# Zeros of the last two sums written by GpSimd ahead of the first rows, and the split of the shared experts one turn sooner

## The chip, the cores and the metric

The kernel runs on one core of one Trainium2 chip. The metric is the device time of one execution in microseconds, as the median over several runs. Work within the core is shared out over TensorE (PE), VectorE (DVE), ScalarE (ACT), GpSimd (POOL) and SyncE (SP), which issues nearly all the transfers. Engines run side by side and wait for one another on semaphores.

## What is computed

The reference is one block of a transformer with adaptive layer norm: attention over 16 sequences of 256 rows of width 128, then a mixture of experts over all 4096 rows (64 experts of inner width 64, the 6 best of the 4 best groups of 8, and 2 shared experts that every row uses).

```python
mod = (silu(c) @ wmod).reshape(16, 6, 1, 128)
sa, ca, ga, sb, cb, gb = (mod[:, k] for k in range(6))      # ga, gb: kept away from 0
h = layernorm(x) * (1 + ca) + sa
x = x + ga * causal_attention(h, Wq, Wk, Wv)
h = layernorm(x) * (1 + cb) + sb
shared = (silu(h @ sg_w.T) * (h @ su_w.T)) @ sd_w.T
scores = sigmoid(h @ gate_w.T) + gate_bias                  # 64 experts in 8 groups
comb = top6_of_top4_groups(scores), normalised              # weights of the experts of a row
routed = sum_e comb[:, e] * ((silu(h @ eg_w[e].T) * (h @ eu_w[e].T)) @ ed_w[e].T)
x = x + gb * (shared + routed)
```

## The kernel before, in words

The 4096 rows are 8 chunks of 512 rows (4 tiles of 128 rows, 2 sequences). The order on every engine is written out by hand. The first stage, up to about 97 us, goes over the chunks in turns i = 0, 1, 2, ...: all engines work on several chunks at once, each at another step. The second stage takes pairs of experts pass by pass over the 8 chunks, the pair of shared experts first, and ends with rows gathered for rarely chosen experts and the output.

The order of DVE in turn i of the first stage (the loop at the end of the kernel text) is: the residual of chunk i-1 (L1543, which writes x_all and waits for PE's attention output), the row maxima of the scores of chunk i in two halves (L1530, each waits for PE's scores and is waited for by ACT's exponentials, L886) with the statistics of chunk i-1 between them, their mean, variance and epsilon (L1505, L1513, L1514), then the place where the diff acts, then from turn 3 on steps 0 to 2 of the routing of chunk i-3 (L1561, L1565, L1569), the inverses of the sums of chunk i (L1536, waits for ACT's exponentials of chunk i), the normalised rows of chunk i+2 (L1521, which PE transposes in turn i+1, L1112), statistics and variance of chunk i+3. Steps 5 to 10 of the routing of a chunk follow in the next turn, between the steps named first.

At the place of the diff two things are done once in turn 3. The last two of the 8 chunks of the sum `acc` (128x1024) are set to zero (L1906), since the shared experts write the first six chunks and later passes add to all of them. The first row of these zeros also serves as the pad row of a table in HBM: SP waits for `acc_zero` late in its loop (L520). And the weights of the shared experts, `gu_raw[0]`, are split into a high part, `gu_hi[0]` (a cast, L1908), and what is left of it, `gu_lo[0]` (`split_low`, a subtraction, L1639). They are used from the second stage on. They come by four transfers that SP issues behind the loads of x (L474, L476), on the semaphore `shared_in`.

POOL writes constants first (L649 to L680), then waits for DVE's first variance and takes the power -0.5 of it (`deviation`, L685). In turn i it splits the rows of chunk i-2 (`split_rows`, L693 and L695, behind ACT's h2T), scales the value weights for chunk i+1 (L706), takes the inverse deviation of the second norm of chunk i-1 with its shift (L685, L688), on which ACT's normalised rows wait (L859), and the inverse deviation of the first norm of chunk i+3.

Of the kernel before, what the change touches and what calls it, by code (L numbers as in the profile page):

```python
# [38 lines left out]
CT = 512  # L39
# [38 lines left out]
FP32_STEPS = NC_ - 2  # L78
# [12 lines left out]
def build(nc, x, cT, wmod, wqT, wkT, wv, gate_wT, gate_bias, w_gu, w_down, ga_dram, comb_dram, mod_dram, tab, x2_dram,  # L91
          rare_dram, out):
    with ExitStack() as ctx:
        def sb(name, shape, dt=F32):
            return ctx.enter_context(nc.sbuf_tensor(name, shape, dt))

        def sem(name):
            return ctx.enter_context(nc.semaphore(name))
# [142 lines left out]
        acc = sb("acc", [P, TOKENS])  # L241
# [93 lines left out]
        acc_zero = sem("acc_zero")  # L335
# [102 lines left out]
        def tiles(c):  # L438
            return slice(TPC * c, TPC * (c + 1))
# [201 lines left out]
        def _(pool):  # L641
# [40 lines left out]
            def deviation(k, c):  # L682

                pool.wait_ge(var_done[k], c + 1)
                nc.gpsimd.tensor_tensor(rstd[k][:], veps[k][:], half_neg[:], ALU.pow).then_inc(rstd_done[k], 1)  # L685
                if k == 1:
                    pool.wait_ge(rstd_done[1], c + 1)
                    nc.gpsimd.tensor_tensor(shift[:], neg_mean[:], rstd[1][:], ALU.mult).then_inc(shift_done, 1)  # L688
# [38 lines left out]
            def mark_chosen(c):  # L727

                pool.wait_ge(comb_done, c + 1)
                nc.gpsimd.tensor_scalar(chosen[:, tiles(c), :], comb[c % 2][:], 0.0, None, ALU.is_gt).then_inc(mask_done, 1)  # L730

            deviation(0, 0)
            deviation(0, 1)
            gate_values(0)
# [741 lines left out]
        def _(dve):  # L1476
            v = nc.vector
# [14 lines left out]
            def sum_stats(k, c):  # L1492

                if k == 0:
                    dve.wait_ge(x_in[c], 16)
                else:
                    dve.wait_ge(x2_done, c + 1)
                for t in range(TPC):
                    ins = v.bn_stats(stats[k][:, t, :], x_all[:, TPC * c + t, :])  # L1499
                ins.then_inc(stats_done[k], 1)  # L1500

            def mean_variance(k, c):
                dve.wait_ge(stats_done[k], c + 1)
                for t in range(TPC):
                    ins = v.bn_aggr(mv[k][:, t, :], stats[k][:, t, :])  # L1505
                ins.then_inc(mean_done[k], 1)

            def variance_eps(k, c):
                dve.wait_ge(mean_done[k], c + 1)
                if k == 1:  # L1510
                    wait(dve, xn_done[1], c)
                if k == 1:
                    v.tensor_scalar(neg_mean[:], mv[1][:, :, 0], -1.0, None, ALU.mult)  # L1513
                v.tensor_scalar(veps[k][:], mv[k][:, :, 1], EPS, None, ALU.add).then_inc(var_done[k], 1)  # L1514

            def normalised_rows(c):

                dve.wait_ge(rstd_done[0], c + 1)
                wait(dve, xnT_done[0], c)
                for t in range(TPC):  # L1520
                    ins = v.tensor_scalar(xn[0][:, t, :], x_all[:, TPC * c + t, :], mv[0][:, t, 0:1],  # L1521
                                          rstd[0][:, t:t + 1], ALU.subtract, ALU.mult)
                ins.then_inc(xn_done[0], 1)

            def maxima(c, q):

                dve.wait_ge(s_mm, BPC * c + q + 1)
                wait(dve, probs_done, BPC * (c - 1) + q + 1)
                for r, w in enumerate((slice(0, P), slice(P, SW))):
                    ins = v.tensor_reduce(neg_max[:, 2 * q + r:2 * q + r + 1], attn_ps[q][:, w], AX_X, ALU.max,  # L1530
                                          negate=True)
                ins.then_inc(max_done, 1)

            def sum_inverses(c):
                dve.wait_ge(probs_done, BPC * (c + 1))
                v.reciprocal(rsum[:], sums[:]).then_inc(rsum_done, 1)  # L1536

            def residual(c):

                dve.wait_ge(rsum_done, c + 1)  # L1540
                dve.wait_ge(o_mm, c + 1)
                for t in range(TPC):
                    ins = v.scalar_tensor_tensor(out=x_all[:, TPC * c + t, :], in0=o_ps[:, t * D:(t + 1) * D],  # L1543
                                                 scalar=rsum[:, t:t + 1], in1=x_all[:, TPC * c + t, :],
                                                 op0=ALU.mult, op1=ALU.add)
                ins.then_inc(x2_done, 1)
# [89 lines left out]
            def split_low(u, n):  # L1636

                dve.wait_ge(pair_high, NC_ * (n + 1))
                v.tensor_tensor(gu_lo[u][:], gu_raw[u][:], gu_hi[u][:], ALU.subtract).then_inc(pair_split, NC_)  # L1639
# [205 lines left out]
            def common_early():  # L1845

                dve.wait_ge(count_mm, FIRST_CHUNKS)
                ranked(v.tensor_reduce(count_f[:], first_ps.rearrange("p (t e) -> p e t", t=TPC), AX_X, ALU.add))
                after_rank()
                ranked(v.scalar_tensor_tensor(out=below[:], in0=count_f[0:E, :], scalar=1.0, in1=ident[0:E, 0:E],  # L1850
                                              op0=ALU.mult, op1=ALU.mult, accum_out=count_f_e[:]))
                after_rank()
                v.tensor_scalar(act[:, 0:1], count_f_e[:], float(MOST), None, ALU.is_gt).then_inc(act_done, 1)

            def place_early():

                dve.wait_ge(pos_mm, 1)
                v.tensor_scalar(base[:], count_ps1, float(FIRST), None, ALU.max)
                link(v.tensor_copy(pos[:, 0:1], place_ps1))
                v.tensor_scalar(onehot[:], place_no[0:E, :], pos[:, 0:1], act[:, 0:1], ALU.is_equal,  # L1860
                                ALU.mult).then_inc(onehot_done, 1)

            def name_early():

                dve.wait_ge(list_mm, 1)
                v.tensor_scalar(first_pairs[:], list_ps1, float(E), None, ALU.add).then_inc(pair_known, 1)

            for i in range(NC_ + 3):


                a, e, b, f, d = i + 3, i + 2, i - 1, i - 3, i - 4
                has_i, has_a, has_e, has_b, has_r, has_d = (0 <= k < NC_ for k in (i, a, e, b, f, d))
                if has_b:
                    residual(b)
                if has_d:
                    route(d, 5)
                if has_i:
                    maxima(i, 0)
                if has_d:
                    route(d, 6)  # L1880
                if has_b:
                    sum_stats(1, b)
                if i == NC_ + 1:
                    place_early()
                if has_d:
                    route(d, 7)
                if has_i:
                    maxima(i, 1)
                if has_d:
                    route(d, 8)  # L1890
                if has_b:
                    mean_variance(1, b)
                if has_d:
                    route(d, 9)
                if has_b:
                    variance_eps(1, b)
                if has_d:
                    route(d, 10)
                if i == NC_:
                    common_early()  # L1900
                if i == 0:
                    dve.wait_ge(weights_in, 16 * 3)
                    v.tensor_scalar(bias_half[:], bias_sb[:], 0.5, None, ALU.add).then_inc(bias_ready, 1)
                if i == 3:

                    v.memset(acc[:, FP32_STEPS * CT:], 0.0).then_inc(acc_zero, 1)  # L1906
                    dve.wait_ge(shared_in, 16 * 4)
                    v.tensor_copy(gu_hi[0][:], gu_raw[0][:]).then_inc(pair_high, NC_)  # L1908
                    split_low(0, 0)
                if has_r:  # L1910
                    route(f, 0)
                if has_r:
                    route(f, 1)
                if has_r:
                    route(f, 2)
                if has_i:
                    sum_inverses(i)
                if has_e:
                    normalised_rows(e)
                if has_r:  # L1920
                    route(f, 3)
                if has_a:
                    sum_stats(0, a)
                if has_r:
                    route(f, 4)
                if i == NC_ + 1:
                    name_early()
                if has_a:
                    mean_variance(0, a)
                if has_a:  # L1930
                    variance_eps(0, a)
# [158 lines left out]
```

## Time and profile before

| | us |
|---|---|
| runs before | 305.7 median (304.73, 305.7, 305.81) |
| the profiled execution | 306.28 |
| its span in the trace | 304.5 |
| busy PE / DVE / POOL / ACT | 273.1 / 234.7 / 182.8 / 143.8 |

The span is the time from the first to the last instruction of the trace, and the 1.8 us by which the execution is longer lie around it. Busy shares are means over stages with different limits, so a share tells little on one place: what is late there is told by the idle time ahead of an instruction and by the chain of waits. The granted clock of TensorE was 0.98 of full speed as a mean.

### The profile page before, as it was taken

Reading aid. Unit: us, or ns where it says so; the run is one execution under the profiler, and the core shown is the slowest. Engines: PE = TensorE matmul, PEld = TensorE weight load, DVE = VectorE, ACT = ScalarE, POOL = GpSimd, SP = SyncE. Lnnn points to the kernel's source line nnn. Section 1 sums busy time; section 2 is a strip of 40 time slices with the busy share of each in tenths; the row PEclk is TensorE's granted clock in tenths of the full one; section 3 lists DMA queues with packets and bytes.
Section 4 is the critical chain, followed back from the end, with each engine's and each line's share of the span. In section 5 each row is a group of like instructions: output and inputs, shape, how many; then the busy total and the mean of one; then the engine's idle time right before and its main releaser. Section 6 shows DMA issues by size and latency. Waiting matters only on the chain.

```text
span 304.5 us, 5258 instructions
## 1 busy us (share of the span) xinstructions
PE 273.1 (90%) x1343; PEld 194.9 (64%) x1343; DVE 234.7 (77%) x783; ACT 143.8 (47%) x333; POOL 182.8 (60%) x202
## 2 busy tenths in 40 slices
PE   8879998699889799999999999597999999998993
PEld 4447887589776466666666665264878656654661
DVE  3658789999889998879587765866999942875686
ACT  1256887667789666322324223123656523324450
POOL 4233356755867796556455779714877744698440
PEclk9999999989999999999999999969999999999998
DMA  5192985486999557699709645499917992000776
GB/s 156 24 314 52 228 235 147 145 231 166 167 204 197 141 108 169 186 231 206 155 3 226 129 121 142 129 225 234 196 35 196 215 228 56 9 17 26 201 189 173
DMA packets 50637, 47.29 MB, mean 155 GB/s; under 512 B 15264, under 2 KB 46528, under 8 KB 48688
## 3 DMA queue, kind: packets, MB, share of 16 engines
q1 hardware_dynamic: 49744, 43.75, 61.1%
q0 software_dynamic: 784, 2.98, 3.3%
q10 hardware_dynamic: 80, 0.23, 0.3%
q8 instruction: 11, 0.18, 0.3%
q14 instruction: 18, 0.15, 0.2%
HBM read 35.36 MB, written 17.88 MB: 175 GB/s over the span
## 4 chain that ended last, share of the span: by engine, by line
PE 33%; DVE 20%; POOL 17%; issue 14%; ACT 9%; DMA 3%; ACTq 1%; DVEq 1%; SPq 0%; POOLq 0%
POOL weighted L773 8%; PE bank L1244 7%; PE bank L1225 4%; PE bank L1227 4%; PE bank L1226 4%; DVE hidden L1647 3%; DMA x_all<-x 3%; ACT hid_hi L939 2%; ACT probs L886 2%; POOL x_dram L818 2%; POOL x_all L803 2%; PE bank L1169 2%; DVE stats L1499 2%; POOL hidden L713 1%; DVE x_all L1738 1%
## 5 line engine op out<-in xcount | busy, mean ns | idle before, releaser
L773 POOL TENSOR_TENSOR weighted<-silu,comb_b 128x512 f32<-128x512 f32 x63 | 82.1, 1304 | 52.2 <-ACT silu L922 51.8
L922 ACT ACTIVATE silu<-bank 128x512 f32<-128x512 f32 x71 | 42.4, 598 | 74.5 <-PE bank L1227 65.1
L1225 PE MATMUL bank<-h_hi,gu_lo 128*128 128x512 f32 x144 | 74.2, 515 | 1.0 <-DVE hidden L1647 0.5
L1647 DVE TENSOR_TENSOR hidden<-bank,weighted 128x512 f32<-128x512 f32 x63 | 43.1, 685 | 33.3 <-POOL weighted L773 33.3
L1227 PE MATMUL bank<-h_hi,gu_hi 128*128 128x512 f32 x144 | 57.3, 398 | 0.0
L1226 PE MATMUL bank<-h_lo,gu_hi 128*128 128x512 f32 x144 | 57.1, 396 | 0.0
L1659 DVE TENSOR_TENSOR acc<-bank,acc 128x512 f32<-128x512 f32 x58 | 39.3, 678 | 0.0
L1225 PEld LDWEIGHTS bank<-h_hi,gu_lo 128*128 128x128 f32 x144 | 27.4, 190 | 15.4 <-issue 9.6
L1226 PEld LDWEIGHTS bank<-h_lo,gu_hi 128*128 128x128 f32 x144 | 27.4, 191 | 12.6 <-issue 8.6
L685 POOL TENSOR_TENSOR rstd<-var_eps,half_neg 128x4 f32<-128x4 f32 x16 | 17.2, 1076 | 26.6 <-DVE var_eps L1514 26.4
L1244 PE MATMUL bank<-hidden,wd_full 128*128 128x512 f32 x60 | 32.1, 617 | 0.0
L1227 PEld LDWEIGHTS bank<-h_hi,gu_hi 128*128 128x128 f32 x144 | 27.3, 190 | 6.3
L1652 DVE TENSOR_TENSOR hid_lo<-hidden,hid_hi 128x512 fp32r<-128x512 f32 x18 | 15.5, 860 | 6.7 <-ACT hid_hi L939 5.3
L939 ACT CAST hid_hi<-hidden 128x512 fp32r<-128x512 f32 x18 | 11.2, 621 | 12.1 <-DVE hidden L1647 10.5
L1244 PE MATMUL bank<-hidden,wd_raw 128*128 128x512 f32 x30 | 15.5, 598 | 1.4 <-DVE acc L1659 1.4
L1499 DVE BATCH_NORM_STATS2 stats<-x_all 128x6 f32<-128x128 f32 x64 | 13.8, 277 | 3.8 <-DMA x_all<-x 3.7
L886 ACT ACTIVATE probs<-bank,neg_max 128x128 f32<-128x128 f32 (+1 forms) x32 | 13.1, 424 | 6.0 <-DVE neg_max L1530 6.0
L849 ACT ACTIVATE hT_both<-bank,modT 128x256 f32<-128x256 f32 x16 | 8.1, 559 | 15.5 <-PE bank L1112 15.5
L859 ACT ACTIVATE xn_both<-x_all,shift,rstd 128x128 f32<-128x128 f32 x32 | 13.3, 498 | 2.3 <-POOL shift L688 2.3
L1244 PEld LDWEIGHTS bank<-hidden,wd_full 128*128 128x128 f32 x60 | 11.2, 194 | 4.3 <-DVE acc L1659 2.1
L693 POOL CAST h_hi<-h2T 128x512 fp32r<-128x512 f32 x8 | 5.1, 635 | 13.9 <-ACT h2T L849 13.9
L1521 DVE TENSOR_SCALAR xn_both<-x_all,mean_var,rstd 128x128 f32<-128x128 f32 x32 | 11.0, 405 | 2.4 <-POOL rstd L685 2.4
(305 smaller groups left out, 576.4 us busy)
## 6 DMA issues: line engine op xcount, KB each, us to landing
comb_b<-comb_dram SPq DMA_DIRECT2D x30, 512.0 KB, 8.3
tab<-mod_dram SPq DMA_DIRECT2D x16, 384.0 KB, 7.3
x_all<-x SPq DMA_DIRECT2D x8, 256.0 KB, 6.7
tab<-x_all SPq DMA_DIRECT2D x8, 256.0 KB, 3.1
x_dram<-x_all SPq DMA_DIRECT2D x8, 256.0 KB, 3.5
tab<-xn_both SPq DMA_DIRECT2D x8, 256.0 KB, 3.7
x_all<-x_dram SPq DMA_DIRECT2D x8, 256.0 KB, 5.1
out<-x_all SPq DMA_DIRECT2D x7, 256.0 KB, 2.4
```

Source lines behind the costliest of these rows:

```text
L685: nc.gpsimd.tensor_tensor(rstd[k][:], veps[k][:], half_neg[:], ALU.pow).then_inc(rstd_done[k], 1)
L773: nc.gpsimd.tensor_tensor(weighted[c % 2][:], silu[c % 2][:], comb_b[u][:, chunk_cols(c)], ALU.mult).then_inc(weighted_done, 1)
L886: ins = nc.scalar.activation(probs[:, q, w], attn_ps[q][:, w], ACT.Exp, bias=neg_max[:, 2 * q + r:2 * q + r + 1], accum_out=sums[:, 2 * q ...
L922: nc.scalar.activation(silu[c % 2][:], gate_ps[c % 2][:], ACT.Silu).then_inc(silu_done, 1)
L939: nc.scalar.copy(hid_hi[c % 2][:], hidden[c % 2][:]).then_inc(high_done, 1)
L1225: nc.tensor.matmul(dst[:], gu_lo[u][:, half, :], hi, start=True, stop=False)
L1226: nc.tensor.matmul(dst[:], gu_hi[u][:, half, :], lo, start=False, stop=False)
L1227: nc.tensor.matmul(dst[:], gu_hi[u][:, half, :], hi, start=False, stop=True).then_inc(done, 1)
L1244: nc.tensor.matmul(out_ps[c % 2][:], wd[:], hidden[c % 2][:], start=True, stop=True).then_inc(down_mm, 1)
L1499: ins = v.bn_stats(stats[k][:, t, :], x_all[:, TPC * c + t, :])
L1647: v.tensor_tensor(hidden[c % 2][:], up_bank(c, ups)[:], weighted[c % 2][:], ALU.mult).then_inc(hidden_done, 1)
L1659: v.tensor_tensor(a, out_ps[c % 2][:], a, ALU.add).then_inc(acc_done, 1)
```

## The change

The zeros of the last two chunks of `acc` are written by GpSimd, behind its constants and ahead of its first `deviation`, in place of DVE in turn 3. The wait for the shared weights, the cast and the subtraction stand in DVE's turn 2 in place of turn 3.

```diff
@@ the program of GpSimd
                 nc.gpsimd.tensor_scalar(chosen[:, tiles(c), :], comb[c % 2][:], 0.0, None, ALU.is_gt).then_inc(mask_done, 1)
 
+            nc.gpsimd.memset(acc[:, FP32_STEPS * CT:], 0.0).then_inc(acc_zero, 1)
             deviation(0, 0)
             deviation(0, 1)
             gate_values(0)
@@ the loop of turns of DVE
                 if i == 0:
                     dve.wait_ge(weights_in, 16 * 3)
                     v.tensor_scalar(bias_half[:], bias_sb[:], 0.5, None, ALU.add).then_inc(bias_ready, 1)
-                if i == 3:
-
-                    v.memset(acc[:, FP32_STEPS * CT:], 0.0).then_inc(acc_zero, 1)
+                if i == 2:
                     dve.wait_ge(shared_in, 16 * 4)
                     v.tensor_copy(gu_hi[0][:], gu_raw[0][:]).then_inc(pair_high, NC_)
                     split_low(0, 0)
```

On DVE in turns 2 and 3, before: the variance of chunk 1 (end of the first half of turn 2) stands directly ahead of the inverses of the sums, and the three instructions stand in turn 3 ahead of the routing of chunk 0.

```order
L1514 TENSOR_SCALAR var_eps<-mean_var 128x4
L1536 RECIPROCAL rsum<-sums 128x4
L1521 TENSOR_SCALAR xn_both<-x_all,mean_var,rstd 128x128 x4
...
L1513 TENSOR_SCALAR neg_mean<-mean_var 128x4
L1514 TENSOR_SCALAR var_eps<-mean_var 128x4
L1906 MEMSET acc 128x1024
L1908 CAST gu_hi<-gu_raw 128x256
L1639 TENSOR_TENSOR gu_lo<-gu_raw,gu_hi 128x256
L1561 SCALAR_TENSOR_TENSOR routing<-routing,bias_half 128x256
```

The same places on DVE after (lines of the changed kernel are one higher up to the place of the diff, and one lower at it):

```order
L1515 TENSOR_SCALAR var_eps<-mean_var 128x4
L1907 CAST gu_hi<-gu_raw 128x256
L1640 TENSOR_TENSOR gu_lo<-gu_raw,gu_hi 128x256
L1537 RECIPROCAL rsum<-sums 128x4
L1522 TENSOR_SCALAR xn_both<-x_all,mean_var,rstd 128x128 x4
...
L1514 TENSOR_SCALAR neg_mean<-mean_var 128x4
L1515 TENSOR_SCALAR var_eps<-mean_var 128x4
L1562 SCALAR_TENSOR_TENSOR routing<-routing,bias_half 128x256
```

The cast and the subtraction have moved ahead of the inverses of turn 2, and in turn 3 the routing follows directly on the variance.

On POOL, after, behind the constants and ahead of the first power of -0.5 (before, L680 is followed directly by L685):

```order
L677 IOTA loop_start 1x15
L679 MEMSET zeros 128x32
L680 MEMSET half_neg 128x4
L732 MEMSET acc 128x1024
L685 TENSOR_TENSOR rstd<-var_eps,half_neg 128x4 x2
L706 TENSOR_TENSOR wv_g<-wv_sb,ga_all 128x256
```

One instruction is added to POOL, and nothing else on it moves.

## Rows read from the trace of the kernel before

**Rows 1.** Chain of waits, turns 3 and 4: start us, us, what.

```profile
45.31 0.91 DVE acc L1906
...
56.54 0.54 DVE neg_max L1530 x2
57.10 0.74 ACT probs L886 x3
```

**Rows 2.** Timeline of DVE, turn 3 to turn 4: start, us, line, op, idle before.

```profile
43.98 0.62 DVE L1530 TENSOR_REDUCE neg_max<-bank 128x1 f32<-128x128 f32 x2 [0.59 <-PE bank L1150]
...
46.14 0.23 DVE L1908 CAST gu_hi<-gu_raw 128x256 fp32r<-128x256 f32 x1
46.47 1.30 DVE L1639 TENSOR_TENSOR gu_lo<-gu_raw,gu_hi 128x256 fp32r<-128x256 f32 x1
47.70 0.95 DVE L1561 SCALAR_TENSOR_TENSOR routing<-routing,bias_half 128x256 f32<-128x256 f32 x1
...
52.47 1.13 DVE L1543 SCALAR_TENSOR_TENSOR x_all<-bank,rsum,x_all 128x128 f32<-128x128 f32 x4
...
57.71 0.39 DVE L1561 SCALAR_TENSOR_TENSOR routing<-routing,bias_half 128x256 f32<-128x256 f32 x1
```

**Rows 3.** Timeline of POOL: constants, turn 2 and turn 3.

```profile
1.04 0.20 POOL L650 MEMSET causal<- 128x128 f32 x1
...
7.19 1.05 POOL L685 TENSOR_TENSOR rstd<-var_eps,half_neg 128x4 f32<-128x4 f32 x1 [3.07 <-DVE var_eps L1514]
...
36.64 1.27 POOL L695 TENSOR_TENSOR h_lo<-h2T,h_hi 128x512 fp32r<-128x512 f32 x1
37.87 0.73 POOL L706 TENSOR_TENSOR wv_g<-wv_sb,ga_all 128x256 f32<-128x256 f32 x1
...
45.11 2.38 POOL L695 TENSOR_TENSOR h_lo<-h2T,h_hi 128x512 fp32r<-128x512 f32 x1
47.45 0.92 POOL L706 TENSOR_TENSOR wv_g<-wv_sb,ga_all 128x256 f32<-128x256 f32 x1
```

**Rows 4.** Timeline of DVE, turn 2.

```profile
36.52 0.16 DVE L1514 TENSOR_SCALAR var_eps<-mean_var 128x4 f32<-128x4 f32 x1
37.53 0.18 DVE L1536 RECIPROCAL rsum<-sums 128x4 f32<-128x4 f32 x1 [0.84 <-ACT probs L886]
37.62 1.57 DVE L1521 TENSOR_SCALAR xn_both<-x_all,mean_var,rstd 128x128 f32<-128x128 f32 x4
...
40.94 1.13 DVE L1543 SCALAR_TENSOR_TENSOR x_all<-bank,rsum,x_all 128x128 f32<-128x128 f32 x4 [0.35 <-PE bank L1172]
```

**Rows 5.** Timeline of ACT, turns 2 to 4.

```profile
39.87 1.65 ACT L859 ACTIVATE xn_both<-x_all,shift,rstd 128x128 f32<-128x128 f32 x4 [0.38 <-POOL shift L688]
...
49.93 1.65 ACT L859 ACTIVATE xn_both<-x_all,shift,rstd 128x128 f32<-128x128 f32 x4 [1.96 <-POOL shift L688]
```

**Rows 6.** Timeline of PE, turns 3 to 5.

```profile
41.79 1.04 PE L1112 MATMUL bank<-ident,xn_both 128*128 128x128 f32 x8
...
50.75 0.63 PE L1112 MATMUL bank<-ident,xn_both 128*128 128x128 f32 x4 [0.33 <-DVE xn_both L1521]
51.73 0.63 PE L1112 MATMUL bank<-ident,xn_both 128*128 128x128 f32 x4 [0.35 <-ACT xn_both L859]
...
58.07 0.55 PE L1157 MATMUL bank<-ident,probs 128*128 128x128 f32 x3 [1.62 <-ACT probs L886]
59.78 0.46 PE L1169 MATMUL bank<-v_both,probsT 128*128 128x128 f32 x2 [1.16 <-ACT probsT L895]
```

**Rows 7.** Busy time by stretch: us, PE, PEld, DVE, ACT, POOL, granted clock, DMA.

```profile
60.70:64.20 3.50, 3.50 (x20) 3.50 (x20) 3.47 (x25) 0.84 (x3) 1.38 (x3) 0.55 0.80 260
...
120.00:180.00 60.00, 59.83 (x248) 39.02 (x247) 46.83 (x95) 17.54 (x35) 36.40 (x33) 1.00 0.69 153
```

**Rows 8.** Timeline of DVE, turn 5.

```profile
67.65 0.92 DVE L1589 TENSOR_SCALAR wsum<-wsum 128x4 f32<-128x4 f32 x1
```

**Rows 9.** Timeline of SP: the last transfer of the shared experts' weights.

```profile
22.01 0.61 SPq L476 DMA_DIRECT2D wd_shared<-w_down  x1
```

## The prediction

> **What bounds the kernel now.** I read the chain of waits first, over the first stage, since the change acts only there. Up to 43.98 us it runs over PE and ACT, and comes to DVE with the second half of the row maxima of turn 3. From there to 57.10 us it stays on DVE, instruction by instruction, until ACT's exponentials of chunk 4 take it over: the memset begins 1.3 us into this stretch [rows 1, 2]. Next the timeline of DVE in turns 2 to 4. In turn 3 it waits 0.59 us for PE's scores and then no more until the maxima of turn 4 [rows 2]; in turn 2 it has two gaps, 0.84 us ahead of the inverses and 0.35 us ahead of the residual [rows 4]. So the place that is cleared is the bound, and the place that takes the work has some room. Then POOL beside them, since the durations there are not those of free instructions [rows 3], and ACT and PE, to see who would be late next [rows 5, 6]. Later on PE is busy for 59.83 of 60 us between 120 and 180 us [rows 7]. It follows the first stage, so what the first stage gives up early moves all behind it, while nothing is made shorter there.
>
> **The memset on GpSimd.** POOL starts its first power at 7.19 us after 3.07 us of idle time, so it has ended its constants at 4.12; DVE's variance ends that wait. The trace has no memset of 1024 columns on POOL. Of 128 columns it took 0.20 us, so the bounds are 0.2 us (no growth) and 8 x 0.20 = 1.6 us, both under 3.07 [rows 3]. DVE took 0.91 us for the same zeros [rows 1]; I take about 1.0, and its price on the path is 0. The cover would be gone only with a memset of over 3 us. SP's wait for the zeros is met long before.
>
> **The memset off DVE, and the split out of turn 3.** The three instructions begin at 45.31 and the routing behind them at 47.70 [rows 1, 2]. In the 2.39 us between, DVE does nothing else. How much comes back depends on POOL. The step of routing took 0.95 us at 47.70, but 0.39 us at 57.71; it ended at 48.65, which is 0.28 us behind POOL's wv_g (47.45 + 0.92 = 48.37) [rows 2, 3]. The subtraction took 1.30 us and ended at 47.77, again 0.28 us behind POOL's h_lo (45.11 + 2.38 = 47.49). Both read two operands in SBUF, and both look held until POOL's instruction was over. In the changed kernel the routing would be ready at about 45.2 us, 0.1 us behind the start of h_lo. The h_lo of turn 2 took 1.27 us, that of turn 3 took 2.38 [rows 3], and the extra 1.11 us is close to the 0.91 + 0.23 us of memset and cast [rows 1, 2], which are then gone. So h_lo ends at 45.11 + 1.27 = 46.38 and the routing at 46.38 + 0.28 = 46.66 in place of 48.65: 1.99 us sooner. The upper bound is the case in which DVE comes first: 45.31 + 0.39 = 45.70, or 2.95 us sooner. The lower bound of this step alone is a routing held as long again by wv_g, 46.38 + 0.73 + 0.28 = 47.39, 1.26 us sooner. I take 1.99, for it has both durations from rows of the same pair of instructions.
>
> The Trainium skill, page "SBUF — State Buffer", section "Who interferes with whom", says that a VectorE instruction with two SBUF inputs and a GpSimd instruction that reads SBUF exclude each other, the later one waiting for the whole of the first; by it the gain is the 1.99 us too, and the two holds of 0.28 us agree. The same section says that a memset on VectorE, having no SBUF input, does not contend; by that rule the memset's going would give POOL nothing, h_lo would have been lengthened by other things, and could end later than 46.38. The row of 2.38 us speaks against it.
>
> **What is late next in turns 3 and 4.** With 1.99 us less, the normalised rows of chunk 5 (they end 1.96 us behind the routing now) are ready at about 48.6 us. PE wants them only when its scores are issued, 0.33 us before 50.75, so DVE is no longer waited for there. The second group of transposes waits for ACT's L859, and this for POOL's shift, 1.96 us at 49.93 [rows 5, 6]. POOL's part becomes 1.11 us shorter at h_lo and 0.19 at wv_g [rows 3], so ACT starts at about 48.6 and is through at 50.3. PE then does both groups without a gap, and is 1.0 us ahead of now at the second half of the scores of turn 4 (about 51.2 to 52.3 in place of 52.2 to 53.3). DVE wants these scores at 56.54 - 1.99 = 54.5 us, long behind. The residual of chunk 3 moves from 52.47 to 50.5; PE's output for it is issued ahead of the scores that end before 50.4 (50.75 - 0.33), so it is there [rows 2, 6]. So DVE stays the bound to the end of turn 4, and the exponentials of chunk 4 start 1.99 us sooner, at 55.1 [rows 1, 2].
>
> **The split in turn 2.** DVE is free at 36.68. The cast comes 0.1 us behind the start of POOL's h_lo (36.64 to 37.91), and the trace does not show a cast in such a place. The bounds: not held, cast and subtraction end at about 38.2 us (the subtraction held by h_lo alone, 37.91 + 0.28); held twice, the cast to 38.1 and the subtraction, by wv_g (37.87 + 0.73), to 38.9 [rows 3, 4]. The inverses then start at 38.2 to 38.9 in place of 37.53, 0.7 to 1.4 us late. Of this the normalised rows give back about 0.4, as their 1.57 us holds a wait for the end of h_lo [rows 4], and the gap of 0.35 us ahead of the residual takes its share. What is left is 0 to 0.65 us at the residual of chunk 2. Behind it stands the gap of 0.59 us ahead of the second maxima of turn 3 [rows 2], which ends by PE's scores, and these don't depend on the residual. So 0 to 0.1 us gets through, and it falls on DVE at 45.2, where the routing has to wait for h_lo in any case. POOL is the other side: if cast and subtraction push it, up to 0.23 + 0.42 = 0.65 us (a two-input instruction of this size took 0.39 free), ACT's normalised rows of chunk 1, which wait for it for 0.38 us now, are late by as much [rows 5]. They end at 39.87 + 1.65 = 41.52, and PE takes them as the second half of eight transposes from 41.79 on, at about 42.2 [rows 6], so 0.7 us are free and nothing comes of that. The weights themselves are no wait: the last of their transfers is issued by 22.6 us, 14 us ahead [rows 9]. I charge 0.1 us for the whole of turn 2; upper bound 0.7 us, if POOL is pushed as much as in turn 3.
>
> **Sum.** -1.99 + 0.1 = -1.9 us. The profiled execution of 306.28 us would take 304.4. It lies 0.6 us over the median of the runs, 305.7 us, so the median to expect is **303.8 us**.
>
> **Rivals.**
> *TensorE's clock.* In turn 4 PE waits 1.62 and 1.16 us, and 0.33 and 0.35 before [rows 6]. Behind these waits the granted clock is 0.55 as a mean over 3.5 us, most of it at 1.2 in place of 2.4 GHz, PE being busy all the time [rows 7]. The change takes away the two small waits and about 0.9 us of the 1.62, so that the clock may stay up. The 3.5 us would hold 1.6 us less. DVE, which is busy for 3.47 of the 3.50 us, lets little of it through, but ACT's h2T and POOL's h_lo of the next turn come sooner and no longer meet DVE's small instruction at 67.65, 0.92 us [rows 8] where others on 4 columns take 0.16 [rows 4]: a further 0.3 to 1.3 us, and the median is 302.5 to 303.5. For it: PE's work comes closer together. Against it: the 1.16 us wait stays as it is.
> *The gain is half absorbed.* If POOL is pushed in turn 2 as it was in turn 3, by 1.1 us, its shift of chunk 1 is late enough to pass PE's 0.7 us of room, and turn 3 starts 0.4 to 0.7 us late; or the instructions behind turn 4 meet POOL's at other moments, each hold costing DVE up to 0.8 us (0.92 against 0.16). Then 0.3 to 1.5 us remain, and the median is 304.2 to 305.4. For it: the row of 2.38 us. Against: in turn 3 most of that came from the memset.
> *Slower.* The same clock, the other way: PE's pieces fall otherwise in time, and the clock goes down at a place where PE is on the chain. Each us at half clock costs 0.45 us on the rate of rows 7; 4.2 us more of low clock eat the 1.9 us, and from 7.6 us on the kernel is slower by over 0.5%. Two to three more falls like the one at 60.7 would do, giving about 307.9 us (9 us x 0.45 = 4.1 us on 303.8). Against it: PE's work is denser and not thinner, and the later stretch of 60 us stands at 1.00 without a gap [rows 7].
> *The change does nothing* would need a slack behind turn 4. The chain of rows 1 leaves none on DVE; I count this with the second rival.
>
> **How the numbers follow.** The forecast, 303.2 to 304.1 us, has 0.50; the clock that stays up 0.14; the half gain (or none) 0.30; slower 0.06. A change of under 0.5% (1.5 us) can't be told from none by a measurement of this kernel, so faster is 0.50 + 0.14 = 0.64, same 0.30, slower 0.06. The range of 8 in 10 goes from 302.5, the lower end of the first rival, to 305.2, most of the way through the half gain; the likeliest case alone has 303.2 to 304.1.
>
> **What would show it.** Right: on POOL a memset of about 1.0 us between 4.1 and 5.3 and the first power still at 7.19; on DVE the routing of chunk 0 directly behind the variance at 45.2, ending near 46.7; POOL's h_lo of turn 3 back at about 1.3 us; ACT's exponentials of chunk 4, second half, at about 55.1; the maxima of turn 3 still waiting for PE at about 43.98. Wrong: a wait for the transfers of the shared weights in turn 2; an h_lo of turn 2 over 2 us with an ACT wait for the shift over 1 us; a granted clock under 1.00 at new places; or a chain that comes to turn 5 less than 1.5 us sooner.

## The result, and the profile after

The changed kernel took 302.36 us as the median of 4 runs (301.65 to 302.53), the kernel before 305.75 (304.73 to 307.01, 4 runs on the same chip): a ratio of 0.9877, 95% interval 0.9844 to 0.9911. A second set (e0 below, 6 and 11 runs) gave 301.80 against 305.60, 0.9865 (0.9832 to 0.9899). The gain is 3.4 to 3.8 us. I had forecast 1.9 us, a median of 303.8 and a range whose lower end was 302.5; the sign was right, the size was not.

| | before | after |
|---|---|---|
| profiled execution | 306.28 | 301.65 |
| its span | 304.5 | 299.8 |
| busy PE / DVE / POOL / ACT | 273.1 / 234.7 / 182.8 / 143.8 | 269.3 / 232.9 / 182.3 / 143.7 |
| mean granted clock | 0.98 | 0.99 |

The timeline of POOL and DVE after, in the order of time: the zeros, and turn 2, where the split now stands (columns as in [rows 2]).

```profile
4.16 0.95 POOL L732 MEMSET acc<- 128x1024 f32 x1
7.02 1.05 POOL L685 TENSOR_TENSOR rstd<-var_eps,half_neg 128x4 f32<-128x4 f32 x1 [1.91 <-DVE var_eps L1515]
...
36.14 0.29 DVE L1907 CAST gu_hi<-gu_raw 128x256 fp32r<-128x256 f32 x1
36.18 1.37 POOL L695 TENSOR_TENSOR h_lo<-h2T,h_hi 128x512 fp32r<-128x512 f32 x1
36.53 1.31 DVE L1640 TENSOR_TENSOR gu_lo<-gu_raw,gu_hi 128x256 fp32r<-128x256 f32 x1
37.76 0.17 DVE L1537 RECIPROCAL rsum<-sums 128x4 f32<-128x4 f32 x1
...
40.58 1.13 DVE L1544 SCALAR_TENSOR_TENSOR x_all<-bank,rsum,x_all 128x128 f32<-128x128 f32 x4
```

POOL still waits 1.91 us for DVE behind the zeros. In turn 2 both gaps of [rows 4] are used up, and the residual starts only 0.08 us later than it did (40.94 before, 40.58 here, in an execution that is 0.44 us ahead since its loads). Below, an instruction of DVE is called held where it takes longer than it does elsewhere while one of POOL is under way.

Turn 3 and the end of turn 4, the answer to [rows 2, 3], again by time:

```profile
43.52 0.62 DVE L1531 TENSOR_REDUCE neg_max<-bank 128x1 f32<-128x128 f32 x2 [0.51 <-PE bank L1151]
44.61 0.42 DVE L1562 SCALAR_TENSOR_TENSOR routing<-routing,bias_half 128x256 f32<-128x256 f32 x1
44.65 1.51 POOL L695 TENSOR_TENSOR h_lo<-h2T,h_hi 128x512 fp32r<-128x512 f32 x1
45.90 1.54 DVE L1522 TENSOR_SCALAR xn_both<-x_all,mean_var,rstd 128x128 f32<-128x128 f32 x4
...
53.94 0.37 ACT L887 ACTIVATE probs<-bank,neg_max 128x128 f32<-128x128 f32 x1 [0.76 <-DVE neg_max L1531]
54.35 0.73 POOL L706 TENSOR_TENSOR wv_g<-wv_sb,ga_all 128x256 f32<-128x256 f32 x1
54.40 0.70 DVE L1515 TENSOR_SCALAR var_eps<-mean_var 128x4 f32<-128x4 f32 x1
```

The routing starts 0.04 us ahead of POOL's h_lo and is not held; h_lo takes 1.51 us, between the 1.27 forecast and the 2.38 of before. The normalised rows and, in turn 4, the variance are held instead: 1.54 us where they took 1.09 in this turn before, 0.70 where 0.16 to 0.17 is usual. The same two in before:

```profile
49.52 1.09 DVE L1521 TENSOR_SCALAR xn_both<-x_all,mean_var,rstd 128x128 f32<-128x128 f32 x4
...
57.55 0.16 DVE L1514 TENSOR_SCALAR var_eps<-mean_var 128x4 f32<-128x4 f32 x1
```

The last reading is the clock. Busy time and granted clock by stretch (columns as in [rows 7]), in before:

```profile
197.00:203.80 6.80, 5.19 (x13) 3.42 (x14) 4.38 (x8) 1.69 (x3) 1.27 (x1) 0.50 1.02 230
```

and in after:

```profile
60.40:63.90 3.50, 2.92 (x21) 2.28 (x19) 3.50 (x21) 2.71 (x8) 3.42 (x4) 1.00 0.88 262
...
195.10:198.50 3.40, 3.40 (x11) 2.81 (x10) 1.15 (x3) 1.69 (x3) 0.71 (x1) 0.50 0.98 210
198.50:205.00 6.50, 5.47 (x23) 3.50 (x22) 4.46 (x8) 2.08 (x4) 2.56 (x3) 1.00 1.08 224
```

The low stretch of [rows 7] is gone, and a later one, of which I had no row, has gone from 6.8 to 3.4 us. Between them PE is at full clock. A third stands in about the last 2 us of both spans, where PE has no more work, and costs nothing. What PE did ahead of turn 5, after:

```profile
54.44 1.01 PE L1158 MATMUL bank<-ident,probs 128*128 128x128 f32 x6
56.67 0.46 PE L1170 MATMUL bank<-v_both,probsT 128*128 128x128 f32 x2 [1.21 <-ACT probsT L896]
```

Of the four waits of [rows 6] only the last is left, 1.21 us here.

**Where the difference between the two traces comes from.** The two executions differ by 4.6 us, of which 0.44 are the lead since the loads. I compared the start of the same DVE instruction in both traces at five places, and took off the lead that each execution had at the statistics of chunk 2 (17.89 us before), where nothing but the loads differs. This table holds all kernels of this study; "gain" is how much sooner than in the trace of before the instruction starts.

| kernel | routing of chunk 0, 47.70 | end of turn 4 (L1591, 57.62) | the same in turn 5, 69.16 | first L1659 of the second stage, 122.24 | L1652 at 208.07 | end of span |
|---|---|---|---|---|---|---|
| after | 2.64 | 2.16 | 3.29 | 3.25 | 4.17 | 4.19 |
| e0 after again | 2.65 | 2.16 | 3.30 | 3.27 | 4.19 | 4.20 |
| e1 zeros only | 1.02 | 1.02 | 2.16 | 2.13 | 2.70 | 2.72 |
| e2 split only | 1.57 | 1.70 | 2.79 | 2.75 | 3.72 | 3.76 |
| e3 memset ahead of routing | 2.37 | 2.04 | 3.14 | 3.12 | 3.99 | 4.05 |
| e4 before, clock up in turn 5 | 0.01 | 0.01 | 1.11 | 1.09 | 1.53 | 1.55 |
| e5 split on GpSimd | 2.64 | 2.15 | 3.40 | 3.23 | 4.35 | 4.37 |
| e6 reduction ahead of routing | 2.31 | 1.98 | 3.09 | 3.07 | 4.17 | 4.52 |
| e8 combine later | 2.63 | 2.14 | 3.07 | 3.05 | 4.48 | 4.48 |
| e9 after, clock up late | 2.65 | 2.16 | 3.29 | 3.24 | 5.47 | 5.49 |
| e10 e6, clock up twice | 2.30 | 1.96 | 3.06 | 3.02 | 5.31 | 5.64 |
| e11 before, clock up twice | 0.01 | 0.02 | 1.12 | 1.07 | 3.33 | 3.31 |
| e12 e5, clock up twice | 2.64 | 2.14 | 3.40 | 3.20 | 5.38 | 5.41 |

After: 2.16 us are there by the end of turn 4 (2.64 at the start of the routing, less the net of the later holds), 1.13 more come in turn 5 and 0.9 more around 200 us. Between turn 5 and 122 us, and from 208 us to the end, nothing changes by more than 0.05 us in this row.

### The profile page after: what moved, and what is told of

It reads as the page before. It is cut to its first block, busy times and chain, and to the rows that moved or that the text cites. A ratio compares the mean times of both kernels' runs of the same rounds, so it can differ in the third digit from the quotient of the medians.

```text
span 299.8 us, 5257 instructions
## 1 busy us (share of the span) xinstructions
PE 269.3 (90%) x1343; PEld 192.6 (64%) x1343; DVE 232.9 (78%) x782; ACT 143.7 (48%) x333; POOL 182.3 (61%) x203
## 4 chain that ended last, share of the span: by engine, by line
PE 31%; DVE 24%; POOL 17%; issue 14%; ACT 9%; DMA 3%; ACTq 1%; DVEq 1%; SPq 0%; POOLq 0%
POOL weighted L774 8%; PE bank L1245 6%; PE bank L1226 5%; PE bank L1228 4%; PE bank L1227 4%; DVE hidden L1648 3%; DMA x_all<-x 3%; ACT hid_hi L940 3%; ACT probs L887 2%; POOL x_dram L819 2%; DVE stats L1500 2%; POOL x_all L804 2%; DVE xn_both L1522 1%; DVE neg_max L1531 1%; DVE x_all L1544 1%
## 5 line engine op out<-in xcount | busy, mean ns | idle before, releaser
L1245 PE MATMUL bank<-hidden,wd_full 128*128 128x512 f32 x60 | 31.4, 605 | 0.0
L685 POOL TENSOR_TENSOR rstd<-var_eps,half_neg 128x4 f32<-128x4 f32 x16 | 17.0, 1063 | 23.7 <-DVE var_eps L1515 23.5
```

The source lines that it names most:

```text
L1245: nc.tensor.matmul(out_ps[c % 2][:], wd[:], hidden[c % 2][:], start=True, stop=True).then_inc(down_mm, 1)
```

## The experiments

My theory behind the result: DVE gives back 2.2 us, and the rest is TensorE's clock, which the denser work keeps up in turn 5. The rival: the hold of the routing, which I had got wrong, makes the difference, and the clock costs nothing on a chain that runs over DVE.

**One part at a time.** e1 has the memset on GpSimd alone, e2 the split in turn 2 alone:

```diff
# e1
+            nc.gpsimd.memset(acc[:, FP32_STEPS * CT:], 0.0).then_inc(acc_zero, 1)
             deviation(0, 0)
...
                 if i == 3:
-                    v.memset(acc[:, FP32_STEPS * CT:], 0.0).then_inc(acc_zero, 1)
# e2
                 if i == 3:
                     v.memset(acc[:, FP32_STEPS * CT:], 0.0).then_inc(acc_zero, 1)
+                if i == 2:
                     dve.wait_ge(shared_in, 16 * 4)
```

> The kernel before, with the zeros on GpSimd alone; the split stays in DVE's turn 3. Theory (DVE's turn 3 is the bound and every us that leaves it comes back): the memset's 0.91 us go, and the cast, now next behind the variance, may meet POOL's h_lo. If the two-input subtraction is held to the end of h_lo as before, the routing of chunk 0 starts about 1.1 us sooner than 47.70, as h_lo is no longer lengthened by the memset. Total 0.9 to 1.3 us below the kernel before. Rival (the gain of 3.4 us comes mostly from the split, the memset being no contender for POOL): h_lo still takes over 2 us and the total is at most 0.5 us below. Where TensorE's low clock of turn 5 (60.4 to 63.9 us in the trace of before) is gone, 0.5 to 1.1 us more.

> The kernel before, with the split alone moved to DVE's turn 2; the zeros stay on DVE in turn 3. Theory: cast and subtraction leave turn 3 (1.56 us from the start of the cast to that of the routing) and also the hold of 0.56 us of the routing by wv_g may go, so 1.5 to 2.1 us below the kernel before, plus 0.5 to 1.1 us where the low clock of turn 5 goes. On POOL the h_lo of turn 3 tells whether a DVE memset holds it: by theory it takes 1.3 + 0.9 = 2.2 us, by the rival (a memset does not contend) 1.3 to 1.4. Rival for the total: the two parts are not additive, since the clock falls or stays as a whole; then this run alone has nearly all 3.4 us.

e1 took 304.22 us (12 runs; ratio 0.9961, 0.9935 to 0.9987), e2 302.57 (6 runs; 0.9907, 0.9876 to 0.9937), before 305.72 beside both. In their traces, POOL's h_lo of turn 3 and DVE's instructions around it; e1:

```profile
45.00 0.29 DVE L1907 CAST gu_hi<-gu_raw 128x256 fp32r<-128x256 f32 x1
45.40 1.30 DVE L1640 TENSOR_TENSOR gu_lo<-gu_raw,gu_hi 128x256 fp32r<-128x256 f32 x1
46.62 0.95 DVE L1562 SCALAR_TENSOR_TENSOR routing<-routing,bias_half 128x256 f32<-128x256 f32 x1
...
45.04 1.38 POOL L695 TENSOR_TENSOR h_lo<-h2T,h_hi 128x512 fp32r<-128x512 f32 x1
```

and e2:

```profile
45.21 0.91 DVE L1905 MEMSET acc<- 128x1024 f32 x1 [0.15 <-issue]
46.04 0.36 DVE L1561 SCALAR_TENSOR_TENSOR routing<-routing,bias_half 128x256 f32<-128x256 f32 x1
...
45.00 2.53 POOL L695 TENSOR_TENSOR h_lo<-h2T,h_hi 128x512 fp32r<-128x512 f32 x1
```

Without the memset h_lo takes 1.38 us, with it 2.53 (1.51 in the changed kernel): the memset pushes POOL by about its own length, 0.91 us, though it started 0.2 us behind h_lo. Over the undisturbed 1.27 us, the 2.53 are 1.26 more, and memset and routing together last 0.91 + 0.36 = 1.27. The Trainium skill, page "SBUF — State Buffer", section "Who interferes with whom", says that a VectorE instruction with at most one SBUF input, outside its 2-port modes, does not contend with GpSimd, and a memset has no input; here it did, and the measurement decides. The parts give 1.02 and 1.70 us by the end of turn 4, and together not the sum but 2.16: the changed kernel meets the hold of 0.54 us at turn 4's variance, which neither part meets (0.16 us in both traces). In both profiled executions the low stretch of turn 5 was gone. In e1 only PE's two small waits of turn 4 had gone; the 1.62 and 1.16 us were still there. I had expected 0.9 to 1.3 us from e1, and 0.5 to 1.1 more with that stretch gone; it gained 1.50 us as a median over executions of both kinds, and 0.96 at equal clock (the row of 0.979 to 0.981 in the table further down).

**Who is held.** e3 and e6 put one instruction ahead of the routing of chunk 0, so that it comes behind the start of h_lo:

```diff
+                if i == 3:
+                    v.memset(spare[:], 0.0)                                       # e3, 128x256
+                    v.tensor_reduce(spare[:], x_all[:, 0:2, :], AX_X, ALU.max)    # e6, in its place
                 if has_r:
                     route(f, 0)
```

> The changed kernel with one more memset of 128x256 (about 0.27 us) on DVE in turn 3, directly ahead of the routing of chunk 0, into a buffer of its own. It makes the routing start behind POOL's h_lo (44.65 us) where it starts 0.04 us ahead of it in the changed kernel. Theory (who comes first holds the other for the whole instruction; this is what my sum had wrong): the routing takes about 1.2 us in place of 0.42, ends near 46.0 in place of 45.03, and chunk 4's second exponentials start about 0.6 to 1.0 us later than 53.94 (the normalised rows then no longer meet wv_g, 1.09 in place of 1.54). Total 0.5 to 1.0 us above the changed kernel. Rival (order does not matter): only 0.27 us or less above it.

> The changed kernel with one reduction more (maximum of 128x256 of x_all into a buffer of its own, about 0.35 us, one SBUF operand) on DVE directly ahead of the routing of chunk 0. The memset of the first trial of this kind itself pushed POOL (h_lo 1.72 us) and the routing behind it was not held (0.36 us). Theory A (a reduction leaves the port to POOL, so h_lo is under way and holds the two-operand routing to its end): h_lo 1.3 us, routing 1.1 to 1.3 us long, total 0.4 to 1.0 us above the changed kernel. Theory B (an instruction that stands queued on DVE directly behind another is never held, only one that has had a semaphore to wait for): routing 0.4 us, h_lo 1.6 to 1.7, and only 0.35 us or less above it.

e3 took 302.89 us, e6 301.38 (6 runs each), where the changed kernel took 301.80 beside e6 (e3 ran on another chip, where before took 305.72). The trace of e3:

```profile
45.08 0.27 DVE L1911 MEMSET spare<- 128x256 f32 x1
45.27 0.36 DVE L1563 SCALAR_TENSOR_TENSOR routing<-routing,bias_half 128x256 f32<-128x256 f32 x1
...
45.04 1.72 POOL L696 TENSOR_TENSOR h_lo<-h2T,h_hi 128x512 fp32r<-128x512 f32 x1
```

and of e6, with turn 4's variance:

```profile
44.80 0.41 DVE L1911 TENSOR_REDUCE spare<-x_all 128x2 f32<-128x256 f32 x1
45.13 1.27 DVE L1563 SCALAR_TENSOR_TENSOR routing<-routing,bias_half 128x256 f32<-128x256 f32 x1
...
47.27 1.11 DVE L1523 TENSOR_SCALAR xn_both<-x_all,mean_var,rstd 128x128 f32<-128x128 f32 x4
55.31 0.16 DVE L1516 TENSOR_SCALAR var_eps<-mean_var 128x4 f32<-128x4 f32 x1
...
44.84 1.27 POOL L696 TENSOR_TENSOR h_lo<-h2T,h_hi 128x512 fp32r<-128x512 f32 x1
```

e3 missed what it was made for: the memset itself pushed POOL, and the routing behind it was free. Its time, 1.1 us above the changed kernel, is near the 0.5 to 1.0 expected, but not by the mechanism expected, and its trace ends only 0.15 us behind. e6 did it. The routing is held: it takes 1.27 us and ends 0.29 us behind h_lo, which keeps its 1.27, as theory A has it. But its price did not follow: the normalised rows (1.11 for 1.54) and turn 4's variance (0.16 for 0.70) are no longer held, and at the end of turn 4 e6 is 1.98 us ahead, with an instruction more, where the changed kernel is 2.16 ahead. In this stage a hold avoided at one place is mostly paid at the next. The rival theory, that the order of these two decides the size of the gain, falls. Nor is e6's lower time a gain of turn 3: the table has it level with the changed kernel at 208 us (4.17 and 4.19), and what it gains comes behind that (see e10).

**TensorE's clock.** e4 is the kernel before with matmuls on zeros in the waits of turn 5 alone:

```diff
                 for q in range(BPC):
+                    if c == 4:
+                        pe.wait_ge(x2_done, c)
+                        keep_warm(5 * q)
                     pe.wait_ge(probs_done, BPC * c + q + 1)
...
+                wait(pe, x2_done, c)
+                if c == 4:
+                    keep_warm(4)
                 pe.wait_ge(v_done, c + 1)
-                wait(pe, x2_done, c)
```

> The kernel before with 9 matmuls on zeros more on TensorE, 5 in its wait of 1.62 us for the second exponentials of chunk 4 and 4 in the wait of 1.16 us behind it; nothing reads their result. Theory: the clock stays at full speed from 60.4 to 63.9 us, and of the 1.75 us that PE gets back there, turn 5 hands on what the changed kernel shows between its turns 4 and 5, 2.60 to 3.74 us ahead, that is 0.5 to 1.1 us; total 0.5 to 1.1 us below the kernel before. Rival (DVE is the bound of turn 5 and PE's low clock costs nothing): within 0.3 us of the kernel before.

e4 took 304.74 us (12 runs; 0.9976, 0.9955 to 0.9998), 0.98 below before, as theory has it. The stretch of [rows 7], in e4:

```profile
60.70:64.20 3.50, 3.50 (x34) 3.50 (x33) 3.47 (x24) 2.10 (x6) 1.38 (x2) 1.00 0.79 259
```

With the same busy time on DVE and POOL (3.47 and 1.38 us) PE gets through 34 matmuls in place of 20. The table has 0.01 us for e4 at the end of turn 4 and 1.11 at that of turn 5. The rival falls: the low stretch costs 1.1 us, in a turn in which DVE is busy for 3.47 of 3.50 us. DVE is on the chain there too, but two of its small instructions take far longer in before than their work: 0.92 us at 67.65 [rows 8] and 0.70 us at 68.55. DVE and POOL there, in before:

```profile
68.55 0.70 DVE L1514 TENSOR_SCALAR var_eps<-mean_var 128x4 f32<-128x4 f32 x1
69.16 0.16 DVE L1591 RECIPROCAL wsum<-wsum 128x4 f32<-128x4 f32 x1
...
67.27 1.27 POOL L695 TENSOR_TENSOR h_lo<-h2T,h_hi 128x512 fp32r<-128x512 f32 x1
68.50 0.73 POOL L706 TENSOR_TENSOR wv_g<-wv_sb,ga_all 128x256 f32<-128x256 f32 x1
```

and in e11, which starts turn 5 with before (0.02 us apart) and has PE's clock up:

```profile
67.66 0.14 DVE L1596 TENSOR_SCALAR wsum<-wsum 128x4 f32<-128x4 f32 x1
68.00 0.16 DVE L1521 TENSOR_SCALAR var_eps<-mean_var 128x4 f32<-128x4 f32 x1
68.07 0.17 DVE L1598 RECIPROCAL wsum<-wsum 128x4 f32<-128x4 f32 x1
...
65.64 1.26 POOL L695 TENSOR_TENSOR h_lo<-h2T,h_hi 128x512 fp32r<-128x512 f32 x1
66.87 0.72 POOL L706 TENSOR_TENSOR wv_g<-wv_sb,ga_all 128x256 f32<-128x256 f32 x1
```

The same two take 0.14 and 0.16 us, and the reciprocal behind them starts at 68.07 where before has it at 69.16. The whole 1.1 us falls within them, since both traces begin them at the same time (67.65 and 67.66). In before each ends within 0.03 us of one of POOL's (68.57 and 68.54, 69.25 and 69.23); in e11 POOL's two are 1.63 us sooner and over before DVE comes to its own. That POOL's work, which PE's slowness makes late, holds them is my reading of these ends; no run took POOL's work away there.

e9 does the same for the late stretch, in PE's wait of 4.37 us ahead of it, and e11 is before with both; e10 and e12 are candidates with both:

```diff
                 if stage == 3 and c == 6:
-                    pe.wait_ge(rare_h, 1)
                     pe.wait_ge(rare_combT_done, 1)
+                    for _ in range(16):
+                        nc.tensor.matmul(rare_ps[:], warm[:, 0:P], warm[:], start=True, stop=True)
+                    pe.wait_ge(rare_h, 1)
```

> The changed kernel with 16 matmuls on zeros more on TensorE in its wait of 4.37 us (190.9 to 195.3 us) ahead of the low clock near 195 us; nothing reads their result. Theory: that low stretch, 3.4 us long in the executions with a mean clock of 0.991 (301.67 us) and twice that in those of 0.986 (302.52), is what is left of the scatter between executions, and each 3.4 us of it costs 0.85 us. It goes, the mean clock is 0.996 in all executions, and the time is 300.8 to 301.0 us, with less scatter. Rival: the chain there runs over DVE and the transfers, and the low clock costs nothing; 301.7 us in all executions.

> The kernel before with the 9 matmuls in turn 5 and the 16 ahead of the low clock near 197 us. With the clock up in both, the difference to the changed kernel with its clock up is what DVE gave back, free of the clock. Theory: 2.5 us, as between the executions of equal mean clock (304.21 and 301.67), of which the trace shows 2.16 at the end of turn 4; so 303.3 to 303.5 us here against 300.8 to 301.0. Rival: most of the change is clock, and the difference is under 1.5 us.

e9 took 300.68 us (5 runs; 0.9848, 0.9824 to 0.9872), e11 302.91 (6 runs; 0.9924, 0.9899 to 0.995), before 305.68 beside them. Both came out lower than expected, by 0.1 and 0.4 us. The wait and the stretch in the changed kernel (e0) and in e9. e0:

```profile
195.29 0.84 PE L1267 MATMUL bank<-ident,x_all 128*128 128x128 f32 x4 [4.37 <-DVE x_all L1743]
...
195.00:205.00 10.00, 9.00 (x32) 6.33 (x32) 5.73 (x10) 3.76 (x7) 2.86 (x3) 0.83 1.07 223
```

e9:

```profile
195.00 0.66 PE L1267 MATMUL bank<-ident,x_all 128*128 128x128 f32 x4 [0.93 <-DVE x_all L1745]
...
195.00:205.00 10.00, 8.71 (x38) 6.29 (x39) 7.03 (x11) 3.77 (x7) 4.25 (x3) 1.00 1.04 232
```

e11 is the run that settles the size. With the clock up in both, the change is worth 302.91 - 300.68 = 2.23 us, near the 2.16 of the traces and my 1.9. The other 1.2 to 1.6 us of the 3.4 to 3.8 are clock: in before it costs 305.68 - 302.91 = 2.8 us, in after 301.80 - 300.68 = 1.1 (these two on different chips).

The executions without a trace fit this. Their mean granted clock falls into steps, and the time goes with it (medians; before: the 34 runs beside e0 to e8; after: 10 runs):

| mean clock | before | after | e1 | e2 | e4 |
|---|---|---|---|---|---|
| 0.990 to 0.992 | 8 runs, 304.21 | 7 runs, 301.67 | 2, 303.06 | 2, 302.19 | 5, 304.25 |
| 0.984 to 0.987 | 2 runs, 304.63 | 3 runs, 302.52 | 3, 303.44 | 4, 302.79 | 7, 304.99 |
| 0.979 to 0.981 | 19 runs, 305.84 | none | 7, 304.88 | none | none |
| 0.975 to 0.976 | 5 runs, 307.12 | none | none | none | none |

The traces tell what a step is: at 0.990 to 0.991 (after, e0, e2) there is the late stretch of 3.4 us alone, at 0.986 (e1, e4) that of 6.8 us alone, at 0.980 (before) both it and the one of turn 5. For the executions without a trace this is inferred from the clock. At the upper step the kernels differ by 2.54 us. Most executions of before stand at 0.981 or below, none of after, e2 or e4, but 7 of 12 of e1, in whose trace PE's wait of 1.62 us is still there. So the median of before is one of a mixture, and what moved it by more than DVE's part is that the mixture changed.

**The split's place, and two candidates.** e5 takes the split off DVE altogether, e8 tries to spare DVE the hold of the normalised rows in turns 4 and 5:

```diff
# e5, POOL's turn 1; DVE's four lines at i == 2 go
+                if i == 1:
+                    pool.wait_ge(shared_in, 16 * 4)
+                    nc.gpsimd.tensor_copy(gu_hi[0][:], gu_raw[0][:]).then_inc(pair_high, NC_)
+                    pool.wait_ge(pair_high, NC_)
+                    nc.gpsimd.tensor_tensor(gu_lo[0][:], gu_raw[0][:], gu_hi[0][:], ALU.subtract).then_inc(pair_split, NC_)
# e8
+                if i + 3 < NC_:
+                    deviation(0, i + 3)
                 if i >= 4:
                     combine(i - 4)
-                if i + 3 < NC_:
-                    deviation(0, i + 3)
```

> The changed kernel with the whole split (cast and subtraction of 128x256) on GpSimd in its turn 1, in its wait of 2.62 us ahead of 28.29 us, in place of DVE's turn 2; the values are the same. Theory (turn 2 has room, so the split there costs nothing that lasts): within 0.3 us of the changed kernel, though the inverses of turn 2 start at about 37.1 again in place of 37.76 and ACT waits 0.66 - 0.38 = 0.3 us less for the shift. Rival (DVE's or POOL's lateness in turn 2 gets through to turn 3): 0.3 to 0.8 us below it.

> The changed kernel with GpSimd's two steps of the routing weights (combine) behind its inverse deviation of chunk i+3 in each turn, in place of ahead of it. Theory (DVE is the bound of turns 4 and 5, and a hold on it costs its full length): DVE's normalised rows of chunks 6 and 7 take 1.1 us in place of 1.94 each, as they no longer meet the first step of combine, and the total is 0.8 to 1.4 us below the changed kernel. Rival: the steps of combine meet other two-operand instructions of DVE a little later (the product of the masks, the residual), or come late for PE, and the gain is under 0.4 us or turns into a loss.

> The changed kernel once more, unchanged, on the chip of the other runs of this group. Theory: 3.0 to 3.7 us below the kernel before, and in the profile the same three gains: chunk 4's second exponentials 2.4 to 3.0 us sooner than in the kernel before when the start is taken off, no low clock near 60 us and another 1.1 us from that, and a second low stretch near 195 us of either 3.4 or 6.8 us. Rival: the clock of turn 5 is not settled by the change, and its low stretch is there in some executions.

e5 took 301.91 us, e0 301.80, e8 302.76 (6 runs each). e5 equals e0 (2.15 and 2.16 us in the table), so the split costs nothing in turn 2. e0 repeated the result, 3.8 us below before (3.0 to 3.7 expected), and none of its six executions has a mean clock under 0.986. e8's median is 1.0 us above that of e0. Its trace has the hold gone in turn 4, and why that is no gain in turn 5:

```profile
57.00 1.08 DVE L1522 TENSOR_SCALAR xn_both<-x_all,mean_var,rstd 128x128 f32<-128x128 f32 x4
...
62.74 0.63 PE L1200 MATMUL bank<-ident,comb 128*64 128x128 f32 x4 [1.88 <-POOL comb L724]
...
64.52 0.62 DVE L1531 TENSOR_REDUCE neg_max<-bank 128x1 f32<-128x128 f32 x2 [0.51 <-PE bank L1151]
```

The combined weights are transposed by PE in the next piece of its turn, and PE waits 1.88 us for them: the rival's "late for PE". The trace shows only a part of the 1.0 us: e8 is 0.23 us behind e0 at the end of turn 5 and no longer at 208 us (4.48 against 4.19). Five of its six executions stand at a mean clock of 0.986, where e0 has one, and at equal clock it is 0.3 to 0.4 us slower (301.98, one execution, against 301.67, and 302.88 against 302.52). So more than half of the loss goes with the clock, and what changed that is not shown.

> A candidate for a faster kernel: the changed kernel with the extra reduction ahead of the routing (301.21 us in its executions at a clock of 0.991, 303.4 in those at 0.981), the 16 matmuls ahead of 195 us and 4 matmuls in the wait of 1.16 us of turn 5. Theory: the two low stretches are gone in every execution, so 301.21 - 0.85 = 300.4 us. Rival: the reduction's 301.21 was a better fall of the clock alone, and the time is that of the kernel with the 16 matmuls.

> A candidate for a faster kernel: the split on GpSimd in its turn 1 (DVE's turn 2 without it), with the 16 matmuls ahead of 195 us and 4 matmuls in the wait of turn 5. Theory: equal within 0.3 us to the changed kernel with its clock up late (300.8 to 301.0), as the split on DVE in turn 2 lies in its gaps. Rival: DVE's turn 2 without the split lets turn 3 begin sooner, 0.3 to 0.6 us faster.

e10 took 300.14 us (5 runs; 0.9825, 0.9801 to 0.9848), e12 300.89 (5 runs; 0.9856, 0.9828 to 0.9884). All three with the clock up late beat both kernels. e10 is the fastest, 1.75% below before, and its five executions (299.87 to 300.48 us) hardly meet those of e9 (300.44 to 301.11). That is no gain of turn 3: e10 is behind e9 at 122 us (3.02 against 3.24) and at 208 us. It passes e9 behind the last instruction of DVE, in the last transfers of the output. e9, in a span of 298.7 us:

```profile
294.93 0.76 DVE L1836 TENSOR_TENSOR x_all<-bank,x_all 128x256 f32<-128x256 f32 x2
```

e10, in a span of 298.7 us too:

```profile
295.24 0.76 DVE L1839 TENSOR_TENSOR x_all<-bank,x_all 128x256 f32<-128x256 f32 x2
```

From there to the end it is 3.77 us in e9 and 3.46 in e10, and likewise 3.76 in e0 and 3.44 in e6. The two kernels with the small spare buffer of the reduction (128x2) are the short ones; e3, whose spare buffer is 128x256, has 3.76. Why is not shown.

## Why the prediction was wrong

- *The bound.* Right: DVE bound turns 3 and 4, and most of what left turn 3 came back.
- *The memset on GpSimd.* Right: 0.95 us against about 1.0, under POOL's wait, which fell from 3.07 to 1.91 us.
- *The routing in turn 3.* Wrong at its place, and near the total in part by luck. I had it held to 46.66, its end 1.99 us sooner; it was not held, and its end came 3.17 us sooner (45.03 against 48.65, less the lead). That is 0.2 us past my upper bound of 2.95, which let the routing start at 45.31; there the memset had stood 0.15 us idle behind the variance. Then the normalised rows gave back 0.45 us and turn 4's variance 0.54, holds that I had not counted in the sum, so 2.16 us were left against my 1.9. The h_lo of turn 3 took 1.51 us and not 1.27. e6, with the hold as I had forecast it, ends turn 4 at 1.98.
- *What is late next.* DVE waited for neither PE nor ACT between 44 and 57 us, as forecast; ACT's exponentials of chunk 4 started at 53.94, 54.4 without the lead of this execution, against 55.1.
- *Turn 2.* Charged 0.1 us, cost 0 (e5, e12).
- *TensorE's clock: the step that failed.* I put the low stretch that goes away down as a rival with a chance of 0.14 and let the forecast keep it. Its price was rightly bounded, 0.3 to 1.3 us against 1.1 measured, and the row that I named for it, DVE's 0.92 us at 67.65, is one of the two at which it was paid; what was wrong was the choice. The rows that spoke for the rival are [rows 6]: three of PE's four waits stood behind DVE's turn 3, and the change was to end two and most of a third. Nor was the stretch in all executions of before, going by their mean clock: 8 of 34 stand at 0.990 or more.
- *A term left out.* The late low stretch of 6.8 us (197 to 203.8) had no place in the sum. I had read the clock from 120 to 180 us, 1.00, and not behind it. The halving of this stretch gave 0.9 us in the traces, and with both clock terms the forecast would have been about 303.8 - 1.1 - 0.9 = 301.8 us, where 302.36 and 301.80 were measured.
- *The rivals.* The half gain and the slower case did not come; the clock fell nowhere new in the traces.

Not settled: why the late stretch is 3.4 us in the traces of after and 6.8 in that of before, PE's wait ahead of it being 4.37 us in both; what decides the clock of turn 5 from one execution to the next, as e1 has the waits of 1.62 and 1.16 us with the low stretch gone in its trace; and what the clock did in the two executions of e6 at 0.981, of which there is no trace.

## What to carry to other kernels

Read the granted clock of the whole span before summing instructions, and list each low stretch with the PE wait ahead of it: a change that fills or removes such a wait can be worth a part of the stretch as well, and a comparison of medians alone mixes the two. A few matmuls on zeros in a long wait show the clock's share in one run, and here they also made the faster kernel. Where two engines hold each other at many places of a tight loop, count on the sum of holds and not on the one at the edited line. And ask of a gain where in the span it falls: e10's last 0.3 us come from the end, not from the place that was edited.

## What was not expected of the hardware

- A DVE memset lengthened a POOL instruction that had started 0.2 us ahead of it by about its own 0.91 us (h_lo 2.53 us with it, 1.38 and 1.51 without; 1.27 undisturbed), and a two-operand instruction directly behind it was not held (0.36 us), while one behind a reduction was (1.27 us).
- 3.5 us at the lower of TensorE's two levels (1.2 GHz) cost 1.1 us of the time, though DVE was busy for 3.47 of these 3.50 us. It is paid in two small DVE instructions of 0.92 and 0.70 us in place of 0.14 and 0.16, which end with POOL's.
- The last transfers of the output ran 0.3 us shorter (3.44 and 3.46 us from DVE's last instruction to the end, in place of 3.76 and 3.77) in the two kernels with the reduction in turn 3 and its 128x2 buffer. No run shows the cause.
